# Eight-expert audio block: the row maxima of the attention scores ride in the contraction of the transposed scores, and ScalarE writes the experts' first norm

### Which function is being tuned?

```python
def _expert(x, Wqkv, bqkv, Wo, bo, g1, be1, W1, bf1, W2, bf2, g2, be2):
    qkv = x @ Wqkv.T + bqkv
    q, k, v = jnp.split(qkv, 3, axis=-1)
    q, k, v = (to_heads(q), to_heads(k), to_heads(v))
    attn = jax.nn.softmax(jnp.einsum('bhqd,bhkd->bhqk', q * scale, k), axis=-1)
    ctx = jnp.einsum('bhqk,bhkd->bhqd', attn, v).transpose(0, 2, 1, 3).reshape(b, s, d)
    ctx = ctx @ Wo.T + bo
    x = _layernorm(x + ctx, g1, be1)          # the first norm
    h = jax.nn.gelu(x @ W1.T + bf1, approximate=False)
    h = jax.nn.gelu(h @ W2.T + bf2, approximate=False)
    return _layernorm(x + h, g2, be2)
...
# the causal layer: scores as above with q and k of 16 + 2 features a head,
scores = jnp.where(mask, scores, jnp.finfo(scores.dtype).min)
attn = jax.nn.softmax(scores, axis=-1)
```

### Which lines change?

The negated maxima are no longer added by matmuls. The stacks of q and k get 8 more rows (96 to 103), so that the contraction of `scores_by_key` has 104 rows. In the k stack GpSimd sets these rows once, to a one in the row of the head and zeros elsewhere. In the q stack each of the 8 rows holds, for one head, the negated maxima of all queries: VectorE turns the 121x8 maxima with four 32x32 transposes and copies the 8 turned rows, 121 columns, to the 8 heads' columns (`max_out`). For unit 0 the rotary rows move behind these, and its `score_max` runs over the rows with zeros in them. `score_max` and `row_max` run two steps ahead in place of one. The first norm of the experts is now written by ScalarE (`first_norm_out`), with a shift that VectorE computes from mean and inverse deviation (`first_norm_shift`).

```diff
@@ -50,7 +50,8 @@
 
 PAIRS = ((0, 0), (0, 1), (0, 2), (1, 0), (1, 1), (2, 0))
 STACK = len(PAIRS) * DH
-STACK_R = STACK + len(PAIRS) * DR
+STACK_M = STACK + H
+STACK_R = STACK_M + len(PAIRS) * DR
 
 SHIFTS = (3, 2)
 X_ROWS = SHIFTS[0] * D_IN
@@ -146,10 +147,12 @@
         v_one = [sb("v_one0", G * H * HP), sb("v_one1", G * H * HP)]
         probs = [sb("probs0", H * T), sb("probs1", H * T)]
         ones = sb("ones", 3 * DH)
-        neg_max = [sb("neg_max0", H, BF16), sb("neg_max1", H, BF16)]
+        neg_max = [sb("neg_max0", HP, BF16), sb("neg_max1", HP, BF16)]
+        neg_max_t = [sb("neg_max_t0", D, BF16), sb("neg_max_t1", D, BF16)]
         h1T = sb("h1T", FC * C)
 
         st6, mv, veps, rstd = sb("st6", G * 6), sb("mv", G * 2), sb("veps", G), sb("rstd", G)
+        shift = sb("shift", G)
         a_st6, a_mv, a_veps, a_rstd = (
             sb(n, 2 * G * k) for n, k in (("a_st6", 6), ("a_mv", 2), ("a_veps", 1), ("a_rstd", 1)))
 
...
@@ -269,9 +276,9 @@
 
             return col["zero"] if unit == 0 else ecol(("bq", "bk")[side], unit - 1)
 
-        def rows_of(unit):
-
-            return STACK_R if unit == 0 else STACK
+        def rows_of(unit, with_max):
+
+            return STACK_R if unit == 0 else STACK_M if with_max else STACK
 
         def steps_before(unit):
 
@@ -359,7 +366,7 @@
                     for side, stack in enumerate((q_stack[0], k_stack[0])):
                         for i, pair in enumerate(PAIRS):
                             if pair[side] == part:
-                                sp.dma_start(stack[STACK + i:STACK_R:len(PAIRS), :],
+                                sp.dma_start(stack[STACK_M + i:STACK_R:len(PAIRS), :],
                                              r_part[part][side * HP:side * HP + ROPE, :]).then_inc(rotary_in.sem, 16)
 
             def send(q, lo, hi, sem):
@@ -430,12 +437,13 @@
 
             def score_max(q, unit, b, step):
 
-                par, mla, n = parity(unit), unit == 0, rows_of(unit)
+                par, mla, n = parity(unit), unit == 0, rows_of(unit, False)
                 if b == 0:
                     pe.wait_ge(q_in[par].sem, q_in[par].at(q, stack_count(unit)))
                     pe.wait_ge(k_in[par].sem, k_in[par].at(q, stack_count(unit)))
                     if mla:
                         pe.wait_ge(rotary_in.sem, rotary_in.at(q, rotary_in.n))
+                        pe.wait_ge(rows_clear.sem, rows_clear.at(q, 1))
                 pe.wait_ge(max_done.sem, max_done.at(q, step))
                 for h in range(H):
                     m = pe.matmul(psum[0:T, h // HG, (h % HG) * T:(h % HG + 1) * T], head(q_stack[par], h, b, n),
@@ -450,24 +458,19 @@
 
             def scores_by_key(q, unit, b, step):
 
-                par, mla, n = parity(unit), unit == 0, rows_of(unit)
+                par, mla, n = parity(unit), unit == 0, rows_of(unit, True)
+                pe.wait_ge(max_rows.sem, max_rows.at(q, step + 1))
                 for half, (freed, ready) in enumerate(((exp_half, b_half), (exp_done, b_done))):
                     at = psum[0:T, 2 + half, 0:C]
                     pe.wait_ge(freed.sem, freed.at(q, step))
                     for h in range(HG):
-                        pe.matmul(at[:, h * T:(h + 1) * T], head(k_stack[par], half * HG + h, b, n),
-                                  head(q_stack[par], half * HG + h, b, n), start=h == 0, stop=True,
-                                  skip_group_check=True)
+                        m = pe.matmul(at[:, h * T:(h + 1) * T], head(k_stack[par], half * HG + h, b, n),
+                                      head(q_stack[par], half * HG + h, b, n), start=h == 0, stop=True,
+                                      skip_group_check=True)
                     if mla:
-                        pe.matmul(at, ident_b[0:T, 0:T],
-                                  causal_b[0:T, T:2 * T].rearrange("p (o k) -> p o k", o=1).to_broadcast([T, HG, T]),
-                                  start=False, stop=True, skip_group_check=True)
-                    if half == 0:
-                        pe.wait_ge(max_done.sem, max_done.at(q, step + 1))
-                    for h in range(HG):
-                        m = pe.matmul(at[:, h * T:(h + 1) * T],
-                                      neg_max[b % 2][0:T, half * HG + h:half * HG + h + 1].to_broadcast([T, T]),
-                                      ident_b[0:T, 0:T], start=False, stop=True, skip_group_check=True)
+                        m = pe.matmul(at, ident_b[0:T, 0:T],
+                                      causal_b[0:T, T:2 * T].rearrange("p (o k) -> p o k", o=1).to_broadcast([T, HG, T]),
+                                      start=False, stop=True, skip_group_check=True)
                     m.then_inc(ready.sem, 1)
 
             def weigh(q, unit, b, step):
@@ -601,14 +604,15 @@
                 a_v(0)
                 value_bias()
                 score_max(0, 0, 0, 0)
+                score_max(0, 0, 1, 1)
                 for b in range(G):
                     if b == 0:
                         pe.wait_ge(bias_done, 1)
-                    if b + 1 < G:
-                        score_max(0, 0, b + 1, b + 1)
                     scores_by_key(0, 0, b, b)
                     if b:
                         weigh(0, 0, b - 1, b - 1)
+                    if b + 2 < G:
+                        score_max(0, 0, b + 2, b + 2)
                 weigh(0, 0, G - 1, G - 1)
                 out_proj(0, 0, mla_ctx, "mla_wo", 0, 6)
                 a_xT(0, 5)
@@ -621,6 +625,7 @@
                 pe.wait_ge(q_top.sem, q_top.at(0, 2))
                 proj_k(0, 1, 6)
                 score_max(0, 1, 0, G)
+                score_max(0, 1, 1, G + 1)
                 pe.wait_ge(q_top.sem, q_top.at(0, 3))
                 pe.wait_ge(k_top.sem, k_top.at(0, 3))
 
@@ -714,13 +719,13 @@
                             a_v(n)
 
                 for i, (qq, unit, b, step) in enumerate(steps):
-                    if i + 1 < len(steps):
-                        score_max(*steps[i + 1])
                     scores_by_key(qq, unit, b, step)
                     if i == 1:
                         pe.wait_ge(w_done.sem, w_done.at(q, -1))
                     if i:
                         weigh(*steps[i - 1])
+                    if i + 2 < len(steps):
+                        score_max(*steps[i + 2])
                     more(unit - 1 if unit else E, b)
                 weigh(*steps[-1])
                 if not ahead:
@@ -793,6 +798,8 @@
                 if ahead:
                     score_max(n, 1, 0, G)
                 tail(E - 1)
+                if ahead:
+                    score_max(n, 1, 1, G + 1)
 
             all_turns(pe, first, turn)
 
@@ -948,6 +955,15 @@
                     act.activation(x1T[:, e * C:(e + 1) * C], bank(5), ACT.Identity, bias=ecol("be1", e),
                                    scale=ecol("g1", e)).then_inc(x1T_done.sem, 1)
 
+                def first_norm_out(e):
+
+                    act.wait_ge(shift_done.sem, shift_done.at(q, e + 1))
+                    act.wait_ge(zsT_done.sem, zsT_done.at(q, e))
+                    for b in range(G):
+                        ins = act.activation(tok(z_tok, b), tok(s_tok, b), ACT.Identity, bias=shift[0:T, b:b + 1],
+                                             scale=rstd[0:T, b:b + 1])
+                    ins.then_inc(zs_done.sem, 1)
+
                 def more_mids(e, b):
 
                     after = (q, e + 3) if e + 2 < E else (n, 0)
@@ -974,6 +990,8 @@
                         act.activation(gT[0:E, :], bank(4, E), ACT.Copy).then_inc(gT_done.sem, 1)
                     if ahead and b == 3 and e < E:
                         {0: a_h_tok, 1: a_x0T, 4: a_latents}.get(e, lambda n: None)(n)
+                    if b == 2 and e > 0:
+                        first_norm_out(e - 1)
                     if b == 3 and e > 0:
                         x1_out(e - 1)
                     if ahead and (e, b) == (5, 3):
...
@@ -1035,6 +1054,8 @@
 
             for t_ in v_one:
                 dve.memset(t_[:, :], 0.0)
+            for t_ in neg_max:
+                dve.memset(t_[:, :], 0.0)
             for i in range(3):
                 dve.memset(ones[:, i * DH:(i + 1) * DH], float(i == 1))
             dve.memset(minus_half[:, :], -0.5).then_inc(zeroed, 1)
@@ -1089,10 +1110,26 @@
             def row_max(q, unit, b, step):
 
                 dve.wait_ge(a_done.sem, a_done.at(q, step + 1))
-                dve.wait_ge(b_done.sem, b_done.at(q, step - 1))
-                dve.tensor_reduce(neg_max[b % 2][0:T, :].rearrange("p (a h) -> p a h", a=2),
+                dve.wait_ge(max_turned.sem, max_turned.at(q, step - 1))
+                dve.tensor_reduce(neg_max[b % 2][0:T, 0:H].rearrange("p (a h) -> p a h", a=2),
                                   psum[0:T, 0:2, 0:C].rearrange("p a (h k) -> p a h k", h=HG),
                                   AX.X, ALU.max, negate=True).then_inc(max_done.sem, 1)
+
```

(75 more changed lines are left out.)

### What does the profiler show before the change?

The page is one execution under the profiler, slowest core; times in us unless marked ns, Lnnn a source line. Parts: engine busy times, 40 slices in busy tenths (PEclk is TensorE's granted clock), DMA queues, the critical chain, the costliest instruction groups (busy, mean ns, idle before and its releaser), DMA issues.

```text
span 964.4 us, 25233 instructions; the slowest of 8 cores (950.1 to 964.4 us)
## 1 busy us (share of the span) xinstructions
PE 869.9 (90%) x9992; PEld 611.2 (63%) x9992; DVE 570.5 (59%) x1625; ACT 527.6 (55%) x958; POOL 290.7 (30%) x355
## 2 busy tenths in 40 slices
PE   6975667999999999999999998999999999897996
PEld 2432446778785558877865577878754677785443
DVE  2343324776754687776636778766456776564346
ACT  2432136667645566666555676666456666654432
POOL 0002013454510254453302444443113445431001
PEclk9985678999999999999999999999999999998887
DMA  5793104433220133433200333424002242420000
GB/s 120 181 284 131 39 25 107 120 93 97 73 63 1 29 96 84 116 86 104 72 2 13 86 93 86 111 66 114 21 0 63 73 116 75 120 69 1 1 0 11
DMA packets 70796, 73.36 MB, mean 76 GB/s; under 512 B 8199, under 2 KB 67607, under 8 KB 70423
## 3 DMA queue, kind: packets, MB, share of 16 engines
q1 hardware_dynamic: 70391, 71.61, 28.1%
q10 hardware_dynamic: 288, 0.14, 0.1%
HBM read 16.45 MB, written 0.99 MB: 18 GB/s over the span
## 4 chain that ended last, share of the span: by engine, by line
PE 70%; DVE 11%; SPq 8%; ACT 4%; issue 3%; DMA 2%; POOL 1%; POOLq 0%; DVEq 0%; ACTq 0%
PE psum L732 11%; PE psum L783 11%; PE psum L489 9%; PE psum L517 6%; PE psum L406 6%; PE psum L441 6%; SPq L349 5%; PE psum L458 5%; PE psum L468 5%; DVE z_tok L1082 4%; PE psum L498 3%; SPq L362 3%; DVE neg_max L1093 3%; PE psum L530 2%; PE psum L564 2%
## 5 line engine op out<-in xcount | busy, mean ns | idle before, releaser
L822 ACT ACTIVATE probs<-psum 121x484 f32<-121x484 f32 x288 | 151.7, 575 | 107.3 <-PE psum L468 106.6
L1093 DVE TENSOR_REDUCE neg_max<-psum 121x8 bf16<-121x968 f32 x144 | 167.4, 1162 | 52.6 <-PE psum L441 31.9
L1391 POOL TENSOR_TENSOR rstd<-veps,minus_half 121x4 f32<-121x4 f32 x64 | 64.7, 1011 | 306.7 <-DVE veps L1077 306.7
L1005 ACT ACTIVATE h1T<-psum,ecols 128x484 f32<-128x484 f32 x128 | 83.9, 664 | 96.5 <-PE psum L732 93.1
L783 PE MATMUL psum<-h1T,w 128*128 128x484 f32 x256 | 129.5, 594 | 0.0
L732 PE MATMUL psum<-x1T,w 128*128 128x484 f32 x256 | 129.3, 596 | 0.0
L441 PEld LDWEIGHTS psum<-k_stack,q_stack 96*121 96x121 bf16 (+1 forms) x1152 | 82.9, 139 | 58.0 <-issue 29.9
L441 PE MATMUL psum<-k_stack,q_stack 96*121 96x121 bf16 (+1 forms) x1152 | 92.6, 225 | 29.4 <-DVE neg_max L1093 14.3
L458 PE MATMUL psum<-q_stack,k_stack 96*121 96x121 bf16 (+1 forms) x1152 | 113.5, 222 | 0.0
L468 PE MATMUL psum<-ident_b,neg_max 121*121 121x121 bf16 x1152 | 112.7, 221 | 0.8 <-DVE neg_max L1093 0.8
L468 PEld LDWEIGHTS psum<-ident_b,neg_max 121*121 121x121 bf16 x1152 | 91.2, 137 | 3.5 <-DVE neg_max L1093 1.1
(11 more groups left out here) (141 smaller groups left out, 1338.2 us busy)
## 6 DMA issues: line engine op xcount, KB each, us to landing
q_stack<-q_part SPq DMA_DIRECT2D x216, 121.0 KB, 2.4
k_stack<-k_part SPq DMA_DIRECT2D x216, 121.0 KB, 2.4
x1T<-in_x SPq DMA_DIRECT2D x16, 468.8 KB, 4.7
w<-in_w SPq DMA_DIRECT2D x2, 2048.0 KB, 15.7
out<-acc SPq DMA_DIRECT2D x3, 242.0 KB
wo<-in_wo SPq DMA_DIRECT2D x1, 512.0 KB, 5.6
bo_rows<-in_bo_rows SPq DMA_DIRECT2D x1, 512.0 KB, 8.0
wq<-in_wq SPq DMA_DIRECT2D x1, 512.0 KB, 6.6
```

Of the source, the lines that this page charges most:

```text
L822: act.activation(probs[b % 2][0:T, half * C:(half + 1) * C], psum[0:T, 2 + half, 0:C], ACT.Exp, scale=MLA_SCALE if unit == 0 else EXP_SCAL ...
L1005: act.activation(h1T[:, c * C:(c + 1) * C], bank(c), ACT.Gelu, bias=ecol(f"bf1_{c}", e)).then_inc(gelu1_done.sem, 1)
L1093: dve.tensor_reduce(neg_max[b % 2][0:T, :].rearrange("p (a h) -> p a h", a=2), psum[0:T, 0:2, 0:C].rearrange("p a (h k) -> p a h k", h=HG) ...
L1391: pool.tensor_tensor(dst[0:T, 0:m], src[0:T, 0:m], minus_half[0:T, 0:m], ALU.pow).then_inc(rstd_sig.sem, 1)
```

### How fast was the old version?

| | before |
|---|---|
| median of the runs | 968.37 us |
| the profiled execution | 966.19 us, span 964.4 us |
| TensorE matmuls | 869.9 us busy, 90% |
| VectorE | 570.5 us busy, 59% |
| ScalarE | 527.6 us busy, 55% |
| GpSimd | 290.7 us busy, 30% |
| chain of waits | PE 70%, DVE 11%, SyncE's queue 8%, ACT 4% |

### Did it help?

Run time went up by 19.7%.

The changed kernel takes 1165.78 us (median of 4 runs, 1159.72 to 1170.87), against 972.05 us of the kernel before beside it: 1.197 times as long, 95% interval 1.187 to 1.206. The prediction was 922 us.

What follows compares the result with a forecast made beforehand. VectorE was to become the bound at 14.1 to 15.1 us a unit, above TensorE's 11.7; at 14.45 us on average, 36 units x 1.28 = 46 us less gives 922 us, between 875 and 962 us.

Steps and rivals of the forecast that it cites:

- the unit as the largest sum of work: Expert attention units: VectorE's 14.1 to 15.1 us of work bounds, above TensorE's 11.7; 14.45 us a unit on average, from 15.73.
- The shift: VectorE, once a unit: a small operation for ScalarE's norm, put at some 0.2 us, inside VectorE's 14.1 to 15.1 us.
- the full clock: TensorE in two expert stretches before the change: busy 46.73 and 47.47 of 50 us at full granted clock; no fall forecast.
- What the removed matmuls free on TensorE: Attention steps: 1152 matmuls adding negated maxima go, 112.7 us or 3.1 us a unit; TensorE falls from 14.8 to 11.7 us.
- The standardization: First norm of the experts, moved from VectorE to ScalarE: takes 2.4 us a unit off VectorE.
- The four transposes: VectorE, each attention step: four small transposes of the maxima add 0.38 us, sized after four small aggregates in a row.
- The copy: VectorE, each attention step: copying turned maxima to eight lanes of 968 elements adds 0.53 to 0.77 us.
- The direction of the load: Attention units: VectorE becomes the bounding engine above TensorE's 11.7 us, and most of TensorE's gain is lost to it.
- The strongest way to a slower kernel: Copy at one element a nanosecond, 1.25 us: VectorE needs 17.0 us a unit, 1014 us; slower by over 2% had 0.09.

### Why was the prediction wrong?

The prediction said that a unit of four steps lasts as long as the engine with the most work in it: TensorE falls from 14.8 to 11.7 us, VectorE rises to 14.1 to 15.1 us, and the kernel ends at 922 us. It ended at 1165.78 us, 1.197 times the time before.

**The main cause.** VectorE works its queue in order, and both parts of the change put work and waits in front of operations that TensorE is waiting for: moving one small operation back in that queue gave back 8.7% of the time, and leaving out most of the new transposes and copies 8.5%. Once a unit TensorE stands still for 2.7 us on average (96.2 us in 35 waits), and behind that idle time its granted clock is at the lower level (0.58 in the mean of the 4 us behind one such wait). From the start of the output projection to the transposes of the normalized tokens a unit took 8.0 us before and 11.1 us after; from there to the next projection 7.1 us and 8.4 us, although this part now holds fewer matmuls. That is 32 x 3.1 + 28 x 1.3 = 136 us of the 180 us that core 5 took longer in its profile. Another 25 us stand at the three changes of groups: from the end of the feed-forward part to the next output projection it takes 32.0 us, where it took 23.6 us. There the scores for the third sequence wait for VectorE, and projections that filled this time before now stand behind them:

```profile
398.99 1.08 PE L449 MATMUL psum<-k_stack,q_stack 96*121 96x121 bf16 x8 [4.29 <-DVE neg_max L1114]
```

Of what is left, 12 us are one feed-forward part that took 71.9 in place of 60.0 us, at a clock of 0.82; no run ties that to the change.

**The step that failed: the unit as the largest sum of work.** With the work that VectorE really got, 735.0 against 570.3 us busy, or 4.6 us a unit, that rule gives 11.9 + 4.6 = 16.5 us a unit and 968 + 36 x 0.8 = 997 us. It misses the measured time by 169 us. What it leaves out is who waits behind what, and what the waits do to the clock:

- The shift for ScalarE's norm, in the prediction only a small operation, stands at the head of VectorE's third step. It waits 1.19 us for GpSimd's power and then takes 1.05 us; the maxima and the normalization of the context stand behind it, and TensorE's weighting behind those. With this operation alone moved behind the two, the kernel took 1065.96 us, 1.110 times before in place of 1.197. ScalarE, which also waits for the shift, waited longer then, so its queue was not what made that place dear. The norm on ScalarE alone, without the new maxima, took 1.059 times the time, although VectorE had 67 us less to do in the norm and 27 us more for the shift.
- The new maxima, with the norm as before, took 1.139 times the time. With three of four transposes and seven eighths of the copy left out, that fell to 1.054. So VectorE's added work is 8.5% of the time, about as much as the place of the shift.
- The last 5.4% stay with the new order, two steps ahead, and with what VectorE still had to do more (650.8 against 570.5 us busy). The scores for maxima close a step on TensorE, VectorE waits for them 1.37 us, and the residual starts 0.77 us after the projection where it had started at once. The change of groups is longer in this run too, 28.9 us against 23.6 us, and with the norm alone changed it is not; that is some 16 of the 51 us. How the 5.4% divide between order and work stays open; no run had the new order by itself.

**The clock.** The prediction took the full clock for granted, as in the stretches before, and saw in less work on TensorE only a gain. In the changed kernel TensorE works 1.05 us of one stretch of 4 us, and the next has a granted clock of 0.58 (1.00 is 2.4 GHz, 0.50 is 1.2 GHz); 16 matmuls take 1.04 us there and 0.62 us once it is up. The Trainium skill, page "TensorE: Matmul & The Clock Gate", section "HAM oscillation — how this bites in real kernels", describes waits that let the clock fall, so that the next part starts slowly each time; the trace agrees, with 0.58 behind the wait. With 28 useless matmuls in each of these gaps the kernel took 1.142 in place of 1.197 times the time before: about 52 us are the clock's, at the least. An estimate from busy times is higher: without the removed matmuls (some 65 us, below) TensorE would have been busy 857 - 65 = 792 us at the clock of the kernel before, and it was busy 907.2 us, 115 us longer, 12 of them in that one feed-forward part.

**Terms of the sum that were mis-sized.** What the removed matmuls free on TensorE was put at their 112.7 us, 3.1 us a unit. But matmuls overlap in the rows. One step of the kernel before, then one of the changed kernel, from the start of the transposed scores to the start of the weighting:

```profile
365.55 0.39 PE L458 MATMUL psum<-q_stack,k_stack 96*121 96x121 bf16 x4
365.77 0.39 PE L468 MATMUL psum<-ident_b,neg_max 121*121 121x121 bf16 x4
365.99 0.39 PE L458 MATMUL psum<-q_stack,k_stack 96*121 96x121 bf16 x4
366.22 0.39 PE L468 MATMUL psum<-ident_b,neg_max 121*121 121x121 bf16 x4
366.54 0.62 PE L489 MATMUL psum<-probs,v_one 121*32 121x121 f32 x16
```

```profile
255.20 0.61 PE L467 MATMUL psum<-q_stack,k_stack 104*121 104x121 bf16 x8
255.74 0.62 PE L492 MATMUL psum<-probs,v_one 121*32 121x121 f32 x16
```

Four matmuls are busy for 0.39 us, but the next four start 0.22 us after them. A step shrinks from 0.99 to 0.54 us, which is 1.8 us a unit and some 65 us in all, so TensorE falls to about 13.0 us a unit and not to 11.7. The standardization was taken to free 2.4 us of each unit on VectorE; it was 67 us in all, 1.9 us a unit. The four transposes were put at 0.38 us a step, after four small aggregates in a row; they took 4 x 205 ns = 0.82 us. The copy was put at 0.53 to 0.77 us and took 541 ns. The shift was put at some 0.2 us a unit and took 0.84 us, since GpSimd works beside it: it takes 164 ns at the shortest and 1051 ns in the median, and in the row shown above ends at 246.65 us, with GpSimd's operation at 246.64 us. The Trainium skill, page "SBUF — State Buffer", section "Who interferes with whom", says that a VectorE instruction with two inputs in SBUF contends with a GpSimd instruction that reads SBUF, for a port that one of them holds exclusively; the trace agrees, with the two ends 0.01 us apart.

**What was right.** The direction of the load: VectorE became the fuller engine (82% of a unit against 78% for TensorE), and little of what TensorE no longer does turned into time: with the norm on VectorE and most of the new transposes and copies left out, putting the removed matmuls back changed the ratio from 1.054 to 1.070, with intervals that overlap. But the prediction still counted on a gain from it, and there was none. The strongest way to a slower kernel that the prediction named, a slow copy at 1.25 us, was not the one that came.

### What carries over to other kernels?

Before work is moved between engines, write down for each wait of the busiest engine which operations stand in front of its releaser in that engine's queue; the sum of work of each engine is only a lower bound, here 997 us for a kernel that took 1166 us. An operation that waits for a third engine belongs behind everything that a busy engine needs soon: moving one such operation was worth 8.7% here. And less work on TensorE is no gain by itself where it already waits for others: longer gaps can cost its clock, and then also the stretches in which it is the bound.

### What was not expected of the hardware?

A 32x32 transpose of 16-bit data on VectorE takes 204 ns with hardly any spread (204 to 209 ns, 576 of them), more than a 121x4 scalar operation (170 ns); four small ones cost 0.82 us, 70% of a maximum over 121x968 (1.16 us). The copy of 8 partitions by 968 columns takes 409 ns at the shortest and up to 1216 ns. And behind an idle time of TensorE of 3.09 us the clock was at its lower level, while it was at the upper one where 28 matmuls of 128 columns, 1.73 us of work, stood in that place.
